# The parts of x get a second buffer and are made two granules ahead, in a granule's third and fourth chunk

**Profiler page.** How to read it: one execution, slowest core, us unless ns; L and a number is a source line. 1 busy time by engine, 2 the same in 40 slices (tenths; PEclk the granted TensorE clock), 3 DMA queues, 4 the chain that set the end, 5 groups by cost and what they waited for, 6 DMA issues and landing times.

```text
span 287.4 us, 3915 instructions
## 1 busy us (share of the span) xinstructions
PE 265.1 (92%) x1182; PEld 214.3 (75%) x1182; DVE 206.6 (72%) x197; ACT 212.2 (74%) x224; POOL 224.7 (78%) x122
## 2 busy tenths in 40 slices
PE   1999999899979999899979997999979997999996
PEld 1996877688867887688857885788858885788885
DVE  0068598488676888688676868688667867698882
ACT  0524679577986799588977799579977799578771
POOL 5110887987889887997799797997799797997880
PEclk9999999799999999999999999999999999999999
DMA  7979874886458871886458672886368654850000
GB/s 142 197 168 209 199 164 96 201 186 146 94 117 197 178 164 37 198 187 153 111 117 201 146 164 65 202 197 148 82 145 201 145 129 100 198 123 0 2 0 0
DMA packets 31848, 39.58 MB, mean 138 GB/s; under 512 B 23248, under 2 KB 23392, under 8 KB 31712
## 3 DMA queue, kind: packets, MB, share of 16 engines
q1 hardware_dynamic: 29168, 38.42, 59.9%
q10 hardware_dynamic: 2448, 1.05, 1.9%
q0 software_dynamic: 224, 0.01, 0.1%
HBM read 5.91 MB, written 0.00 MB: 21 GB/s over the span
## 4 chain that ended last, share of the span: by engine, by line
POOL 36%; PE 22%; issue 22%; DVE 9%; ACT 7%; DMA 2%; DVEq 1%; POOLq 0%; ACTq 0%
POOL z_lo L268 23%; POOL z_hi L264 6%; POOL parts L251 6%; DVE z L398 6%; PE acc L600 5%; PE acc L596 4%; PE acc L597 4%; ACT sums L317 3%; PE acc L543 3%; PE acc L534 3%; ACT z_hi L323 2%; PE sums L525 2%; DMA x_all<-W 2%; DVE x_sum L388 1%; POOL parts L256 1%
## 5 line engine op out<-in xcount | busy, mean ns | idle before, releaser
L268 POOL TENSOR_TENSOR z_lo<-z,z_hi 128x1024 fp32r<-128x1024 f32 x64 | 153.6, 2408 | 33.7 <-ACT z_hi L323 31.2
L316 ACT ACTIVATE z_hi<-sums 128x1024 fp32r<-128x1024 f32 x64 | 65.7, 1027 | 51.7 <-DVE z L398 51.7
L403 DVE TENSOR_TENSOR z_lo<-sums,z_hi 128x1024 fp32r<-128x1024 f32 x64 | 78.1, 1221 | 35.8 <-ACT sums L317 34.8
L596 PE MATMUL acc<-z_hi,w_hi 128*128 128x512 f32 x256 | 102.2, 399 | 0.3 <-DVE w_lo L472 0.3
L597 PE MATMUL acc<-z_hi,w_lo 128*128 128x512 f32 x256 | 101.8, 398 | 0.0
L398 DVE TENSOR_TENSOR z<-sums,x_rep 128x1024 f32<-128x1024 f32 x64 | 78.0, 1218 | 21.8 <-PE sums L525 21.6
L600 PE MATMUL acc<-z_lo,w_hi 128*128 128x512 f32 x256 | 82.3, 403 | 11.9 <-POOL z_lo L268 11.9
L600 PEld LDWEIGHTS acc<-z_lo,w_hi 128*128 128x128 f32 x256 | 47.9, 191 | 27.2 <-POOL z_lo L268 17.3
L317 ACT ACTIVATE sums<-sums 128x1024 f32<-128x1024 f32 x64 | 65.5, 1024 | 0.0
L596 PEld LDWEIGHTS acc<-z_hi,w_hi 128*128 128x128 f32 x256 | 48.8, 191 | 11.6 <-DVE w_lo L472 0.6
L597 PEld LDWEIGHTS acc<-z_hi,w_lo 128*128 128x128 f32 x256 | 49.0, 191 | 11.1
(11 more groups left out here) (71 smaller groups left out, 111.9 us busy)
## 6 DMA issues: line engine op xcount, KB each, us to landing
x_rep<-x_all SPq DMA_DIRECT2D x128, 128.0 KB, 2.3
stack<-parts SPq DMA_DIRECT2D x128, 128.0 KB, 2.3
x_all<-x SPq DMA_DIRECT2D x8, 512.0 KB, 4.0
x_all<-W SPq DMA_DIRECT2D x1, 512.0 KB, 5.5
x_all<-W ACTq DMA_DIRECT2D x1, 512.0 KB, 9.3
x_all<-W ACTq DMA_DIRECT2D x1, 256.0 KB, 10.7
turns<-turns_in ACTq DMA_DIRECT2D x1, 256.0 KB, 10.4
rolls_f<-rolls_in SPq DMA_DIRECT2D x1, 128.0 KB, 10.5
```

The costliest lines, as they stand in the source:

```text
L268: nc.gpsimd.tensor_tensor(z_lo[:, s, t, :], z[:, s, t - AC, :], z_hi[:, s, t, :].bitcast(F32), ALU.subtract).then_inc(LO[t], 1)
L316: nc.scalar.activation(z_hi[:, s, t, :], bank, ACT.Square).then_inc(rounded, 1)
L403: nc.vector.tensor_tensor(z_lo[:, s, t, :], flat(sums[:, t, :, :]), z_hi[:, s, t, :].bitcast(F32), ALU.subtract).then_inc(LO[t], 1)
L596: nc.tensor.matmul(out(h), w_hi[:, t, :], cut, start=start, stop=False)
```

**Starting point.**

- time, median of 3 runs: 289.33 us (288.18 to 289.58)
- time of the profiled execution: 289.24 us
- span of the profiled execution: 287.4 us
- busy: PE / PEld: 265.1 us (92%) / 214.3 us (75%)
- busy: DVE / ACT / POOL: 206.6 us (72%) / 212.2 us (74%) / 224.7 us (78%)
- POOL z_lo (line 268), 64 subtractions: 153.6 us busy, 2408 ns each
- POOL parts (lines 251 and 256), 15 subtractions: 19.3 us and 16.9 us busy
- chain that ended last: POOL 36%, PE 22%, issue 22%, DVE 9%, ACT 7%

**Computes.**

```python
def _cin_layer(W, b, xk, x0):
    return jnp.einsum('ohm,bhd,bmd->bod', W, xk, x0) + b[None, :, None]
h1 = _cin_layer(W1, b1, x0, x0)
h2 = _cin_layer(W2, b2, h1, x0)
h3 = _cin_layer(W3, b3, h2, x0)
stacked = jnp.concatenate([h1, h2, h3], axis=1)
pooled = stacked.sum(axis=2)
return pooled @ W_out + b_out
```

**Modification.**

`parts` gets a second buffer, chosen by the granule's number modulo 2. The first granule makes the parts of granule 1 in its first and second chunk, and every granule up to the sixth makes those of granule G + 2 in its third (x) and fourth (squares) chunk. POOL's subtraction for the squares comes behind the chunk's own three operations, where it stood ahead of them. The load of x is a granule earlier as well, and the loop over granules has a body of two, with the first granule and the last three written out.

```diff
-        parts = sb("parts", [P, KINDS, COLS])
+        parts = sb("parts", [P, 2, KINDS, COLS])
...
         def over_granules(engine, body):
-            body(0, True, False)
-            with engine.Fori(1, GRANULES - 1) as G:
-                body(G, False, False)
-            body(GRANULES - 1, False, True)
+
+            body(0, 0, True)
+            with engine.Fori(0, (GRANULES - 4) // 2) as pair:
+                body(2 * pair + 1, 1, True)
+                body(2 * pair + 2, 0, True)
+            for G in range(GRANULES - 3, GRANULES):
+                body(G, G % 2, G + 2 < GRANULES)
...
+            load_x(1)
+
+            def granule(G, slot, ahead):
+                first, last = isinstance(G, int) and G == 0, isinstance(G, int) and G == GRANULES - 1
                 if last:
                     return
-                load_x(G + 1)
...
-                    stack_kinds(G + 1, g)
+                    stack_kinds(G + 1, g, 1 - slot)
 
                 sp.wait_ge(x_in, 16 * (G + 2))
                 sp.nop(nofuse=True)
+                if ahead:
+                    load_x(G + 2)
...
-            def sq_low(G):
+            def sq_low(G, slot):
                 pool.wait_ge(sq_done, G + 1)
-                nc.gpsimd.tensor_tensor(parts[:, 3, :].bitcast(F32R), parts[:, 3, :], parts[:, 2, :],
+                nc.gpsimd.tensor_tensor(parts[:, slot, 3, :].bitcast(F32R), parts[:, slot, 3, :], parts[:, slot, 2, :],
                                         ALU.subtract).then_inc(sq_lo_done, 1)
...
-                    if g == 1 and not last:
-                        sq_low(G + 1)
                     low_of(n, s, AC)
                     ad_high(n, s, first and g == 0)
                     low_of(n, s, AD)
-                    if g == 0 and not last:
-                        x_low(G + 1)
+                    if g < 2 and first:
+                        (x_low, sq_low)[g](1, 1)
+                    if g >= 2 and ahead:
+                        (x_low, sq_low)[g - 2](G + 2, slot)
...
-                    if g == 1 and not last:
-                        square_full(G + 1)
+                    if g == 1 and first:
+                        square_full(1, 1)
+                    if g == 3 and ahead:
+                        square_full(G + 2, slot)
                     if more:
                         squared(n, s, DD, early)
-                    if g == 0 and not last:
+                    if g == 0 and first:
+                        x_high(1, 1)
+                        square_high(1, 1)
+                    if g == 2 and ahead:
+
                         for quad in range(QUADS):
                             act.wait_ge(stack_in[quad], 16 * KINDS * (G + 1))
-                        x_high(G + 1)
-                        square_high(G + 1)
+                        x_high(G + 2, slot)
+                        square_high(G + 2, slot)
```

More of the change, by code:

```diff
@@ L186, in rep, with stack_kinds @@
                                  x_all[FIELDS * g:FIELDS * (g + 1), bass.ds(G * COLS, COLS)]).then_inc(rep_in[g], 16)
-            def stack_kinds(G, g):
+            def stack_kinds(G, g, slot):
                 for k in range(KINDS):
@@ L193, in stack_kinds @@
                     sp.dma_start(stack[FIELDS * k:FIELDS * (k + 1), g, :].bitcast(F32),
-                                 parts[FIELDS * g:FIELDS * (g + 1), k, :]).then_inc(stack_in[g], 16)
+                                 parts[FIELDS * g:FIELDS * (g + 1), slot, k, :]).then_inc(stack_in[g], 16)
             sp.dma_start(w3_sb, W3.rearrange("o h m -> o (h m)")).then_inc(w3_in, 16)
@@ L200, in _ @@
             rep(0, 0)
-            stack_kinds(0, 0)
+            stack_kinds(0, 0, 0)
             rep(0, 1)
-            stack_kinds(0, 1)
+            stack_kinds(0, 1, 0)
             for g in (2, 3):
                 rep(0, g)
-                stack_kinds(0, g)
-            def granule(G, first, last):
+                stack_kinds(0, g, 0)
+            load_x(1)
+            def granule(G, slot, ahead):
+                first, last = isinstance(G, int) and G == 0, isinstance(G, int) and G == GRANULES - 1
                 if last:
                     return
-                load_x(G + 1)
                 def next_rep(g):
@@ L247, in _, with x_low @@
             pool.dma_start(cols[UNITS:P, 0:1], W_out[0:UNITS, :]).then_inc(cols_late_in, 16)
-            def x_low(G):
+            def x_low(G, slot):
                 pool.wait_ge(x_hi_done, G + 1)
-                nc.gpsimd.tensor_tensor(parts[:, 1, :].bitcast(F32R), x_cols(G), parts[:, 0, :],
+                nc.gpsimd.tensor_tensor(parts[:, slot, 1, :].bitcast(F32R), x_cols(G), parts[:, slot, 0, :],
                                         ALU.subtract).then_inc(x_lo_done, 1)
-            def sq_low(G):
+            def sq_low(G, slot):
                 pool.wait_ge(sq_done, G + 1)
-                nc.gpsimd.tensor_tensor(parts[:, 3, :].bitcast(F32R), parts[:, 3, :], parts[:, 2, :],
+                nc.gpsimd.tensor_tensor(parts[:, slot, 3, :].bitcast(F32R), parts[:, slot, 3, :], parts[:, slot, 2, :],
                                         ALU.subtract).then_inc(sq_lo_done, 1)
@@ L269, in low_of @@
                                         ALU.subtract).then_inc(LO[t], 1)
-            x_low(0)
+            x_low(0, 0)
             low_of(0, 0, AC)
@@ L297, in _, with x_high, square_high, square_full @@
             act.dma_start(turns[:].rearrange("p t c -> p (t c)"), turns_in).then_inc(consts_in, 16)
-            def x_high(G):
+            def x_high(G, slot):
                 act.wait_ge(x_in, 16 * G + 16)
[L301 to L307, removed]
+                nc.scalar.activation(parts[:, slot, 0, :].bitcast(F32R), x_cols(G), ACT.Copy).then_inc(x_hi_done, 1)
+            def square_high(G, slot):
+                nc.scalar.activation(parts[:, slot, 2, :].bitcast(F32R), x_cols(G), ACT.Square).then_inc(sq_hi_done, 1)
+            def square_full(G, slot):
+                nc.scalar.activation(parts[:, slot, 3, :], x_cols(G), ACT.Square).then_inc(sq_done, 1)
             def squared(n, s, t, first):
@@ L333, in _ @@
             nc.scalar.activation(low[0:UNITS, 2:4, :], low[0:UNITS, 0:2, :], ACT.Square).then_inc(table_in, 1)
-            x_high(0)
-            square_high(0)
-            square_full(0)
+            x_high(0, 0)
+            square_high(0, 0)
+            square_full(0, 0)
             for part in range(2):
@@ L418, in _ @@
             dve.wait_ge(sq_done, 1)
-            nc.vector.tensor_tensor(parts[:, 3, :].bitcast(F32R), parts[:, 3, :], parts[:, 2, :],
+            nc.vector.tensor_tensor(parts[:, 0, 3, :].bitcast(F32R), parts[:, 0, 3, :], parts[:, 0, 2, :],
                                     ALU.subtract).then_inc(sq_lo_done, 1)
```

**Forecast.** TensorE was taken to bound three chunks of four, with POOL's late z_lo stalling the other. Six granules at 2.3 us save 14 us: 289.3 to 275.3, plus 0.5 for small waits, 275.8 us; range 273.0 to 281.0 in 8 of 10 cases.

**Effect.** Run time went down by 4.2%.

The kernel takes 277.44 us after the change (274.69 to 277.69, four runs), 289.45 us before (288.18 to 290.56, four runs on the same chip). The ratio is 0.958, with a 95% interval of 0.9549 to 0.961: 12.0 us less, where the forecast was 275.8 us, 13.5 us less than 289.3.

The account below looks back on a forecast made before the run.

Parts of the forecast that it names:

- TensorE bounds the rest: Kernel before: TensorE bounds three chunks of four; four undisturbed 7.36 us chunks take 29.4 us, against a granule of 31.73 us.
- The sum: Second to seventh granule: six at 2.3 us each, 14 us; 289.3 - 14 gives 275.3 us, with small waits 275.8 us.
- POOL's order: Squares' subtraction behind the chunk's own z_lo: idle 1.79 us goes; POOL falls behind 0.9 us in each of two chunks.
- the lead: POOL ahead of TensorE: estimated at 2 to 3 us, so TensorE should not feel the extras.
- the DMAs: Stack DMAs, with two granules in hand: start earlier and wait for nothing new.
- the floor: A granule without the stall: four chunks of 7.36 us, 29.4 us.
- the allowance of 0.5 us for small waits: Added to 275.3 us for small waits that remain, giving 275.8 us.
- The step on the first granule: First granule: same wait, 1.83 us, but two sets of parts, 4.8 us more on POOL; expected to gain nothing.
- The risk named: Smaller POOL lead: stalls move to fourth chunks, first granule pays 4.8 us, 294 us; slower by over 0.5% had chance 0.04.

**Why the prediction was right.**

The main cause of the gain: before the change POOL stood idle 1.8 us in each granule but the last, waiting for ACT's full square in the middle of its own queue, with the z_lo that TensorE wants next behind that wait. The change takes this idle time away. With ACT's full square moved ahead in the old kernel, and nothing else, POOL's idle time was gone and the kernel took 277.41 us, as the whole change does (277.44), against 289.71. That the two times are equal is in part chance. In the second to the seventh granule this one move gave back 9.86 us, about four fifths of the 12.46 us of the whole change; another 3.0 us came in the first granule (27.98 us against 31.01), where it left TensorE neither a long wait nor a fall of its clock.

**TensorE bounds the rest.** It was said that TensorE stalls in one chunk of four, and that without the stall four chunks of 7.36 us make a granule of 29.4 us. Right: granules of 31.64 to 31.80 us became 29.55 to 29.70 us. The place was misread: the prediction put the wait into the second chunk of the granule, but the wait at 148.14 lies in the chunk that TensorE begins at 142.99, its third. It is POOL that works on that chunk's tiles during the second, one chunk ahead. The sum does not hang on this. What is left of the difference is small. In the third to the seventh granule the first chunk takes 7.53 to 7.56 us. There a weight load for the roll of DD starts 0.28 us late, at 98.69, and the profile puts that down to "issue"; DVE's rest of DD, which the roll has to wait for, ends at 97.36 + 1.22 = 98.58. By its timeline DVE is never idle from 91.71 to 98.58, so its rest of DD is late because that stretch began late, behind a wait of 1.43 us for ACT's square of the sums (90.65 to 91.68). Ahead of that square ACT makes two of the parts (at 87.85 and 88.79), which the change moved to this place; at the same place in the old kernel DVE waited 0.88 us. ACT's full square of x comes later, at 93.53, and did not hold DVE. This reading of the rows was not tested by a run.

**POOL's order.** It was said that the subtraction behind the chunk's own work ends the idle wait, and that an extra in each of two chunks uses up 1.8 us of a lead of 2 to 3 us. Right in kind, and cautious in size: the lead, which the prediction put at 2 to 3 us without a row, was 3.75 us ahead of the extras, 2.91 us behind the first and 2.15 us behind the second, so the two used up 1.6 us. With POOL's order left as it was and only ACT's full square earlier, 4.8 us of extras in a row caused no wait either, but the lead fell to 0.35 us. So the idle 1.8 us were what made TensorE wait, and the new order and places add a margin of 1.8 us to that.

**Each half alone.** The prediction gave the credit to the order and said of the DMAs only that they would start earlier and wait for nothing new. That was wrong for the first granule, where TensorE waits 2.16 us for them, and it left out that the late subtraction needs parts made two granules ahead. With the subtraction for the squares moved behind the chunk's own work and nothing else changed, with one buffer, the kernel took 294.91 us: the waits for z_lo turned into seven waits for the stack DMAs that start from that subtraction, 13.7 us in all. They cost about as much as the old ones (granules whose clock did not fall took 31.42 to 31.50 us), and the kernel became slower because in its profiled run the clock fell behind four of them, where it fell once in the old kernel's; a fall costs about 1.6 us. With two buffers and early parts but the old order it took 286.43 us. One half gives -3.3 us, the other +5.2 us, both together -12.0 us; neither half's time tells what the pair does.

**The sum.** Forecast were six granules at 2.3 us, 14 us; they gave 12.46 us, 2.08 us each. The step that was mis-sized is the floor: 29.4 us, four times one undisturbed chunk, where real granules take 29.6 us on average. That is most of the 1.5 us by which the six fell short; with the 0.46 us below it makes 2.0 us, of which the allowance of 0.5 us for small waits covered a part, and the time came out at 277.44 us where 275.8 was said. The step on the first granule was "I expect it to gain nothing", and it lost 0.46 us (31.01 to 31.47). The reason given, more subtractions on POOL, was not the one. TensorE's wait for z_lo (1.83 us) was traded for one for stack<-parts (2.16 us), since this granule has no parts in hand and its squares' subtraction ends 4.2 us later. With the old order in that granule alone, the DMA wait went and the wait for z_lo was back (1.80 us).

**The clock in the first granule.** No term of the sum had it. Windows of the changed kernel behind the 2.16 us wait:

```profile
core 0: us, PE busy (x) PEld busy (x) DVE busy (x) ACT busy (x) POOL busy (x), PEclk, DMA share, GB/s
55.90:58.00 2.10, 2.08 (x6) 1.71 (x7) 1.31 (x2) 1.14 (x3) 2.02 (x2) 0.65 0.86 195
58.00:60.00 2.00, 2.00 (x6) 1.52 (x6) 1.13 (x2) 2.00 (x3) 2.00 (x2) 0.52 0.91 209
60.00:62.00 2.00, 2.00 (x11) 1.61 (x10) 1.15 (x1) 2.00 (x3) 2.00 (x2) 1.00 0.92 215
```

For about 3.4 us (worked out from the means of 0.65 and 0.52) the granted clock is at half, the lower of TensorE's two levels (1.2 of 2.4 GHz). By its timeline a matmul starts every 0.43 us there (59.01, 59.44) and every 0.23 us afterwards (60.37, 60.60). The chunk takes 8.91 us in place of 7.4. The old kernel has the same fall in its first granule, from about 53 to 57 us, so the change neither brought it nor cured it in the profiled run. One of the four runs of the changed kernel had a mean granted clock of 1.000 and took 274.69 us; the other three had 0.991 to 0.993 and took 277.32 to 277.69. The difference of 2.6 to 3.0 us is more than the 1.5 us of one fall, and no trace of the faster run was kept, so the rest of it stays open. Nor does the mean clock alone tell the time: with POOL's old order back in the changed kernel, runs with means of 0.989 and 0.997 both took 286.42 us. The Trainium skill, page "TensorE: Matmul & The Clock Gate", section "What's actually happening", says that a hardware monitor sets the clock by how busy TensorE has been of late; the rows agree in that the clock falls behind a stall, and show that not every stall does it.

**The risk named.** "POOL's lead is smaller than I think", with the stall moved to another chunk and 294 us at the end. It did not come: no wait for POOL's z_lo is left in TensorE's record, and in the steady granules the z_lo of AC was ready at least 2.1 us before TensorE took it up.

**What to carry to other kernels.**

When a fast engine waits for a slow one, look at the slow one's idle time inside its own queue before its busy time. Here POOL was busy only 78% of the span, and a fixed order made it wait 1.8 us for another engine's product with urgent work behind it; having its maker, ACT, issue that product about 4 us earlier brought the whole time down by 12 us, as much as a second buffer and a new schedule did. Then look at the margin that is left: the early product left POOL 0.35 us ahead of TensorE, the new schedule 2.15 us, and its steady granules are 0.4 us shorter. And before work is moved later on one engine, ask who reads it: the order alone turned a wait for POOL into one for the DMAs that start from POOL's result.

**What the runs showed of the hardware.**

Stalls of nearly the same length had different effects on TensorE's clock. With the order alone moved in the old kernel, waits of 2.19, 2.16 and 2.12 us (first, third and fifth granule) were each followed by a chunk of 8.95 to 8.98 us, with a granted clock of 0.81 in the third granule's; waits of 1.65, 1.62 and 1.78 us (second, fourth and sixth) by one of 7.31 to 7.39 us, with a clock of 1.00 in the fourth's. But length alone does not decide it. With the old order back in the changed kernel, a wait of 2.07 us in the first granule was followed by no fall, and the chunk took 10.00 us. In the old kernel one of 1.83 us in the first granule was followed by one, and so was one of 1.80 us with the old order in the first granule alone; these chunks took 11.05 and 11.00 us. What decides it was not tested.

POOL's subtraction of 128 x 1024 took 2.41 us and DVE's, with one operand in PSUM, 1.22 us. The Trainium skill, page "GPSIMD Engine Reference", section "Elementwise — side-by-side cycle accounting", measures a ratio of 1.96 for a two-input addition; here it is 1.97, and the trace agrees, though the page compares the same addition on both engines and here only DVE reads PSUM. Moving other work beside POOL's subtraction changed it little: its mean for z_lo lay between 2406 and 2417 ns in all six kernels (2408 before, 2417 after).
